# Attention scores in one 96-row contraction instead of two 128-row ones, with three small steps of attention moved from VectorE to GpSimd

### What is the reference?

```python
def _L1_gnn_ref(h, adj, Wq, bq, Wk, bk, Wv, bv, Wo, bo):
    q = split_heads(h @ Wq.T + bq)
    k = split_heads(h @ Wk.T + bk)
    v = split_heads(h @ Wv.T + bv)
    scale = 1.0 / np.sqrt(D_HEAD)
    scores = jnp.einsum('bhqd,bhkd->bhqk', q, k) * scale
    mask = (adj == 0)[None, None, :, :]
    scores = jnp.where(mask, -jnp.inf, scores)
    attn = jax.nn.softmax(scores, axis=-1)
    out = jnp.einsum('bhqk,bhkd->bhqd', attn, v)
    out = out.transpose(0, 2, 1, 3).reshape(b, n, D_MODEL)
    return out @ Wo.T + bo
x = _layernorm(x + _L0_gnn_ref(...), axis=-1)   # message passing
x = _layernorm(x + _L1_gnn_ref(...), axis=-1)   # attention, as above
x = _layernorm(x + _L2_gnn_ref(...), axis=-1)   # graph attention
x = _layernorm(x + _L3_gnn_ref(...), axis=-1)   # attention, as L1
```

### What does the change do?

- The three products of a head's scores now stand above each other in 96 contraction rows: `q_stack` holds high, high, low of q and `k_stack` high, low, high of k, so that one matmul does what two did.
- To fill them, each graph has 24 transfers of 64 KB (3 slots x 4 blocks, for q and for k) in place of 4 of 128 KB and 8 of 64 KB.
- GpSimd no longer copies k; it takes over the spreading of reciprocals, the normalisation and the low part of the attention output. The zeroing of `qz` at the start is gone.

```diff
-        k_low_sb = sb("k_low_sb", [P, DT, N], F32R)
-        qz = [sb(f"qz{i}", [P, HG, 2, DT, N], F32R) for i in range(2)]
+        q_stack = [sb(f"q_stack{i}", [P, HG, DT, N], F32R) for i in range(2)]
+        k_stack = [sb(f"k_stack{i}", [P, HG, DT, N], F32R) for i in range(2)]
...
+                def stack(dst, a, slot, src, done):
+                    sp.dma_start(dst[slot * DH:(slot + 1) * DH, a].bitcast(F32).rearrange("p t n -> p (t n)"),
+                                 src[a * DH:(a + 1) * DH].bitcast(F32).rearrange("p t n -> p (t n)")
+                                 ).then_inc(done, 16)
+
+                def stack_q(g):
+
                     sp.wait_ge(S["q_low"], g.count(1, 1))
                     part(sp)
                     wait(sp, S["scores_ps"], g.count(H, -H))
                     for a in range(HG):
-                        rows_a = slice(a * DH, (a + 1) * DH)
-                        beside = slice((a ^ 1) * DH, ((a ^ 1) + 1) * DH)
-                        sp.dma_start(qz[g.par][rows_a, a].bitcast(F32).rearrange("p a t n -> p (a t n)"),
-                                     q_parts[rows_a].bitcast(F32).rearrange("p a t n -> p (a t n)")
-                                     ).then_inc(self.qz_ready[g.par], 16)
-                        sp.dma_start(qz[g.par][beside, a, HIGH].bitcast(F32).rearrange("p t n -> p (t n)"),
-                                     q_parts[rows_a, HIGH].bitcast(F32).rearrange("p t n -> p (t n)")
-                                     ).then_inc(self.qz_ready[g.par], 16)
-
-                def mix_k(g):
+                        stack(q_stack[g.par], a, 0, q_parts[:, HIGH], self.q_stacked[g.par])
+                        stack(q_stack[g.par], a, 1, q_parts[:, HIGH], self.q_stacked[g.par])
+                        stack(q_stack[g.par], a, 2, q_parts[:, LOW], self.q_stacked[g.par])
+
+                def stack_k(g):
 
                     sp.wait_ge(S["k_low"], g.count(1, 1))
-                    sp.wait_ge(S["k_copied"], g.count(1, 1))
                     for a in range(HG):
-                        rows_a = slice(a * DH, (a + 1) * DH)
-                        beside = slice((a ^ 1) * DH, ((a ^ 1) + 1) * DH)
-                        sp.dma_start(k_mixed[g.par][beside, a % 2].bitcast(F32).rearrange("p t n -> p (t n)"),
-                                     k_low_sb[rows_a].bitcast(F32).rearrange("p t n -> p (t n)")
-                                     ).then_inc(self.k_mixed_ready[g.par], 16)
+                        stack(k_stack[g.par], a, 0, k_parts[:, HIGH], self.k_stacked[g.par])
+                        stack(k_stack[g.par], a, 1, k_parts[:, LOW], self.k_stacked[g.par])
+                        stack(k_stack[g.par], a, 2, k_parts[:, HIGH], self.k_stacked[g.par])
...
                 def step(g):
+                    if g.has(-1):
+                        recip_rows(g + -1)
                     if g.has(1):
                         self.pool_residual(pool, g + 1, [bias_o[self.L][:]] * NT)
-                        k_copy(g + 1)
                     if g.has(-2):
                         self.pool_rstd(pool, g + -2)
+                        self.pool_normalize(pool, g + -2)
+                    if g.has(-1):
+                        o_low(g + -1)
                 return step
...
                     if h == 0:
-                        pe.wait_ge(self.qz_ready[g.par], g.turns(32 * HG, 32 * HG))
-                        pe.wait_ge(self.k_mixed_ready[g.par], g.turns(16 * HG, 16 * HG))
+                        pe.wait_ge(self.q_stacked[g.par], g.turns(48 * HG, 48 * HG))
+                        pe.wait_ge(self.k_stacked[g.par], g.turns(48 * HG, 48 * HG))
                     wait(pe, S["max_ready"], g.count(H, h - 1))
                     for qt in range(NT):
-                        for i in range(2):
-                            last = nc.tensor.matmul(ps[:, BANK_S + h % 2, qt * N:(qt + 1) * N],
-                                                    qz[g.par][:, a, i, ot, qt * P:(qt + 1) * P],
-                                                    k_mixed[g.par][:, a % 2, ot, :], start=(i == 0), stop=(i == 1))
+                        last = nc.tensor.matmul(ps[:, BANK_S + h % 2, qt * N:(qt + 1) * N],
+                                                q_stack[g.par][0:3 * DH, a, ot, qt * P:(qt + 1) * P],
+                                                k_stack[g.par][0:3 * DH, a, ot, :], start=True, stop=True)
                     last.then_inc(S["scores_ps"], 1)
...
                 def q_high(g):
                     act.wait_ge(S["q_ps"], g.count(1, 1))
                     p = g + -1
-                    wait(act, self.qz_ready[p.par], p.turns(32 * HG, 32 * HG))
+                    wait(act, self.q_stacked[p.par], p.turns(48 * HG, 48 * HG))
                     biased(q_parts[:, HIGH], BANK_PROJ, bias_q[self.L], S["q_high"])
 
                 def k_high(g):
                     act.wait_ge(S["k_ps"], g.count(1, 1))
-                    biased(k_mixed[g.par][:, 0], BANK_PROJ + 1, bias_k[self.L], S["k_high"])
+                    p = g + -1
+                    wait(act, self.k_stacked[p.par], p.turns(48 * HG, 48 * HG))
+                    biased(k_parts[:, HIGH], BANK_PROJ + 1, bias_k[self.L], S["k_high"])
...
-                        if h == 5 and before:
-                            o_low(g + -1)
                         if h == 6 and g.has(2):
                             self.dve_xt_low(dve, g + 2)
-                        if h == 7 and g.has(-2):
-                            self.dve_normalize(dve, g + -2)
                 return step
```

More of the change, by code:

```diff
@@ L162, in graph_layers_kernel @@
         mj_high, mj_low = k_mixed[1], q_parts
+        k_parts = k_mixed[0]
         deg_b = o_t
@@ L211, in graph_layers_kernel @@
         bias_product = sem("bias_product")
-        qz_zeroed = sem("qz_zeroed")
         prepared = sem("prepared")
@@ L270, in prep_gpsimd @@
             nc.gpsimd.memset(minus_half[:], -0.5).then_inc(consts_ready, 1)
-            for i in range(2):
-                nc.gpsimd.memset(qz[i][:].bitcast(F32).rearrange("p a b c d -> p (a b c d)"), 0.0).then_inc(qz_zeroed, 1)
             for i, (high, low, col, n) in enumerate(columns):
@@ L454, in pool_rstd, with pool_normalize @@
                                         ).then_inc(self.s["rstd_ready"], 1)
-            def dve_normalize(self, dve, g):
-                dve.wait_ge(self.s["rstd_ready"], g.count(1, 1))
-                wait(dve, self.stored[g.par], g.turns(16))
+            def pool_normalize(self, pool, g):
+                pool.wait_ge(self.s["rstd_ready"], g.count(1, 1))
+                wait(pool, self.stored[g.par], g.turns(16))
+                part(pool)
                 for nt in range(NT):
-                    last = nc.vector.tensor_scalar(y_out[:, g.par, nt * D:(nt + 1) * D], self.y(g)[:, nt, :],
+                    last = nc.gpsimd.tensor_scalar(y_out[:, g.par, nt * D:(nt + 1) * D], self.y(g)[:, nt, :],
                                                    mean_var[:, nt, 0:1], rstd[:, nt:nt + 1],
@@ L620, in __init__ @@
             def __init__(self, L):
-                super().__init__(L, ["q_ps", "k_ps", "v_ps", "q_high", "q_low", "k_high", "k_copied", "k_low", "v_ready",
+                super().__init__(L, ["q_ps", "k_ps", "v_ps", "q_high", "q_low", "k_high", "k_low", "v_ready",
                                      "scores_ps", "max_ready", "exp_ready",
@@ L627, in __init__ @@
                                      "o_ready", "o_high", "o_low"])
-                self.qz_ready = [sem(f"L{L}_qz_ready{p}") for p in range(2)]
-                self.k_mixed_ready = [sem(f"L{L}_k_mixed_ready{p}") for p in range(2)]
+                self.q_stacked = [sem(f"L{L}_q_stacked{p}") for p in range(2)]
+                self.k_stacked = [sem(f"L{L}_k_stacked{p}") for p in range(2)]
             def sync(self, sp):
                 S = self.s
-                def spread_q(g):
-                    if g.is_number(0):
-                        sp.wait_ge(qz_zeroed, 2)
+                def stack(dst, a, slot, src, done):
[3 more added lines that the diff above has]
+                def stack_q(g):
                     sp.wait_ge(S["q_low"], g.count(1, 1))
@@ L668, in step @@
                     if g.has(1):
-                        spread_q(g + 1)
-                        mix_k(g + 1)
+                        stack_q(g + 1)
+                        stack_k(g + 1)
                     if g.has(-2):
@@ L676, in gpsimd, with recip_rows, o_low @@
                 S = self.s
-                def k_copy(g):
-                    pool.wait_ge(S["k_high"], g.count(1, 1))
+                def recip_rows(g):
+                    pool.wait_ge(S["recip_ready"], g.count(1, 1))
+                    wait(pool, S["recip_t_ps"], g.count())
                     part(pool)
-                    nc.gpsimd.tensor_copy(k_mixed[g.par][:, 1].rearrange("p t n -> p (t n)"),
```

(26 more changed lines are left out.)

### Where does the old version spend its time?

The page is one execution under the profiler, slowest core; times in us unless marked ns, Lnnn a source line. Parts: engine busy times, 40 slices in busy tenths (PEclk is TensorE's granted clock), DMA queues, the critical chain, the costliest instruction groups (busy, mean ns, idle before and its releaser), DMA issues.

```text
span 1467.1 us, 40955 instructions
## 1 busy us (share of the span) xinstructions
PE 1380.2 (94%) x11768; PEld 1246.7 (85%) x11768; DVE 1237.5 (84%) x4289; ACT 1098.5 (75%) x3315; POOL 332.4 (23%) x658
## 2 busy tenths in 40 slices
PE   5999979999999999999689998799999999999996
PEld 4888878989899898989588887689888898989985
DVE  6888758888988899888768887589888988898887
ACT  3444468888888888888567775688888888888885
POOL 5555511111211111111012223111112111121110
PEclk9999989999999999999989999899999999999999
DMA  4333343334333343333112222433334333433331
GB/s 140 108 113 111 101 99 87 102 88 100 98 88 100 92 101 93 93 93 93 51 73 100 101 100 79 106 90 95 95 96 99 90 100 88 101 97 87 99 89 49
DMA packets 87601, 138.87 MB, mean 95 GB/s; under 512 B 18289, under 2 KB 38385, under 8 KB 87537
## 3 DMA queue, kind: packets, MB, share of 16 engines
q1 hardware_dynamic: 87536, 138.09, 34.8%
HBM read 12.20 MB, written 8.39 MB: 14 GB/s over the span
## 4 chain that ended last, share of the span: by engine, by line
PE 81%; DVE 8%; issue 5%; ACT 2%; DMA 1%; SPq 1%; DVEq 1%; POOL 1%; POOLq 0%; ACTq 0%
PE ps L237 34%; PE ps L733 16%; PE ps L743 16%; PE ps L758 9%; PE ps L403 3%; PE ps L772 2%; DVE stats L434 1%; DVE probs L1137 1%; DVE probs_t L1192 1%; DVE probs_t L1146 1%; PE ps L1063 1%; ACT probs L846 1%; DMA x_res<-y_out 0%; DMA x_in<-x_res 0%; DVE mean_var L442 0%
## 5 line engine op out<-in xcount | busy, mean ns | idle before, releaser
L846 ACT ACTIVATE probs<-probs,neg_max 128x256 f32<-128x256 f32 x1024 | 510.3, 502 | 59.2 <-DVE neg_max L924 55.9
L924 DVE CUSTOM_DVE_ANT_0 probs<-ps,mask 128x256 f32<-128x256 f32 x1024 | 391.0, 419 | 73.2 <-PE ps L733 68.9
L733 PE MATMUL ps<-k_mixed,qz 128*128 128x256 f32 x2048 | 347.5, 292 | 19.2 <-DMA x_res<-y_out 17.8
L743 PE MATMUL ps<-ident,probs 128*128 128x128 f32 x2048 | 315.2, 276 | 2.4 <-ACT probs L846 2.2
L733 PEld LDWEIGHTS ps<-k_mixed,qz 128*128 128x128 f32 x2048 | 281.1, 192 | 20.6 <-DMA x_res<-y_out 18.2
L743 PEld LDWEIGHTS ps<-ident,probs 128*128 128x128 f32 x2048 | 231.1, 140 | 57.9 <-issue 51.0
L854 ACT ACTIVATE probs_t<-ps 128x512 f32<-128x512 f32 x256 | 152.0, 594 | 121.9 <-PE ps L743 121.9
L932 DVE COPY probs_t<-ps 128x512 f32<-128x512 f32 x256 | 176.3, 688 | 42.2 <-PE ps L743 39.3
L846 ACT ACTIVATION_READ_ACCUMULATOR probs<-probs,neg_max 128x1 f32 x1024 | 196.0, 191 | 0.0
L682 POOL CAST k_mixed<-k_mixed 128x512 fp32r<-128x512 f32 x64 | 39.1, 611 | 651.0 <-ACT k_mixed L822 651.0
L758 PE MATMUL ps<-probs_t,v_sb 128*32 128x256 f32 x2048 | 137.0, 384 | 16.2 <-issue 11.2
(11 more groups left out here) (185 smaller groups left out, 3486.2 us busy)
## 6 DMA issues: line engine op xcount, KB each, us to landing
qz<-q_parts SPq DMA_DIRECT2D x256, 128.0 KB, 2.4
x_res<-y_out SPq DMA_DIRECT2D x96, 256.0 KB, 2.3
x_in<-x_res SPq DMA_DIRECT2D x96, 256.0 KB, 2.3
qz<-q_parts SPq DMA_DIRECT2D x256, 64.0 KB, 2.0
k_mixed<-k_low_sb SPq DMA_DIRECT2D x256, 64.0 KB, 2.0
x_in<-in_x SPq DMA_DIRECT2D x32, 256.0 KB, 2.8
out_y<-y_out SPq DMA_DIRECT2D x32, 256.0 KB, 2.2
x_res<-in_L_gnn_W SPq DMA_DIRECT2D x3, 256.0 KB, 4.8
```

The lines of the kernel that those rows point to most:

```text
L733: last = nc.tensor.matmul(ps[:, BANK_S + h % 2, qt * N:(qt + 1) * N], qz[g.par][:, a, i, ot, qt * P:(qt + 1) * P], k_mixed[g.par][:, a % 2 ...
L743: last = nc.tensor.transpose(ps[:, BANK_PT + h % 2, kt * N + qt * P:kt * N + (qt + 1) * P], probs[:, h % 4, qt, kt * P:(kt + 1) * P], iden ...
L846: last = nc.scalar.activation(probs[:, h % 4, qt, :], probs[:, h % 4, qt, :], ACT.Exp, bias=neg_max[:, g.par, j:j + 1], scale=-1.0, accum_ ...
L924: last = nc.vector.tensor_tensor_reduce(probs[:, h % 4, qt, :], ps[:, BANK_S + h % 2, qt * N:(qt + 1) * N], mask[:, qt, :], -SCALE, HIGHES ...
```

### How long did it take before?

| what | value |
|---|---|
| timed runs | 1467.96, 1470.79, 1470.17 us |
| span of the profiled execution (its own time is given by no other figure) | 1467.1 us |
| busy TensorE, VectorE, ScalarE, GpSimd | 1380.2 (94%), 1237.5 (84%), 1098.5 (75%), 332.4 us (23%) |
| chain that ended last | TensorE 81%, VectorE 8% |
| score matmuls, line 733 | 2048, 347.5 us busy |
| granted TensorE clock, 1000 to 1300 us | 1.00 |
| TensorE, VectorE, ScalarE, GpSimd busy from 1000 to 1300 us | 296.1, 268.4, 251.4, 52.3 us |
| VectorE: low part of the output (L956), normalisation (L460), spreading of reciprocals (L941) | 0.69 us once, 0.73 and 0.62 us for two, for each graph |
| share of the 16 DMA engines, 1000 to 1300 us | 0.39 |

### Faster or slower?

The kernel now needs 33.5% more time.

The kernel takes 1962.63 us (median of 4 runs, 1956.87 to 1964.89) where it took 1470.48 us beside them: the ratio is 1.335, 95% interval 1.3324 to 1.3376, or 492 us more.

What follows compares the result with a forecast made beforehand. The prediction took the closed loop through SyncE's 24 issues as the bound: 5.9 + 23 x 0.62 + 2.0 = 22.2 us a step, 62 steps x 5.7 = +353 us, plus two openings of some 6 us: 1835 us, range 1750 to 1930.

Steps and rivals of the forecast that it cites:

- this loop: In attention, head 0's scores, next projection and 24 issues form a closed circle; period goes from 16.5 to 22.2 us.
- its part for the issues: On SyncE's queue, 24 issues one after another: 23 x 0.62 us to the start of the last.
- the head of the loop: From head 0's scores to the first q issue, with the next graph's projection behind those scores: 5.9 us.
- could add to it: On TensorE, a lower granted clock after the idle gaps could lengthen the time; no size given.
- TensorE's wait: In attention, TensorE with 14.6 us of work waits about 7 us a graph for the k transfers.
- The smaller terms: On SyncE's queue, 23 x 0.62 us for issues and 2.0 us from the last issue to its landing.
- where the layers open and end: Two openings of the pipeline add some 6 us each.
- The matmuls saved: On TensorE, one score matmul for two saves about 0.24 us a head, 1.9 us a graph, 123 us over 64 graphs.
- has room for them: GpSimd can take three steps from VectorE, freeing about 2 us a graph on an engine that was not the bound.
- The strongest other side: Issues under about 0.37 us each fit the loop under TensorE's work, saving 123 us: 1347 us; faster given 0.04.

### Why was the prediction right in direction and mechanism, and too low?

**The cause of the loss.** The change fills its stacks with 24 small transfers a graph, issued one by one on SyncE's queue, each of which holds the queue for 0.63 us, at any of the sizes tried (q's twelve issues took 7.49 us at 32 KB each, 7.50 us at 64 KB; six of 128 KB took 3.7 us). With half the issues and the same bytes the kernel took 1466.1 us; with the same issues and half the bytes 1956.0 us; as changed 1962.6 us. That TensorE's work does not hide them is due to a loop: head 0's scores of a graph wait for its last transfer, the q projection of the next graph stands behind those scores on TensorE, and the transfers of the next graph wait for that projection. Two buffers for the stack do not open it: TensorE waited 5.7 us for the last transfer in nearly every step. The prediction named this loop and priced it at 22.2 us a step, where 23.97 were measured; its part for the issues was right (forecast 14.3 us from the first issue to the start of the last, measured 14.5).

The Trainium skill, page "SBUF — State Buffer", section "The DMA setup-cost knee", has a fixed cost of some 2 us per transfer, mostly completion, with a smaller setup of about 50 ns and a few hundred ns. The trace agrees on the sum (2.0 us from the start of an issue to its landing); what it adds is that SyncE's share, 0.63 us here, is serial over all transfers of this queue, while the landings overlap.

**The step of the prediction that failed: the head of the loop.** It was taken as 5.9 us from head 0's scores to the first issue, from a trace in which TensorE never idled, and a lower clock was mentioned as something that "could add to it" with no price. Behind each idle gap of nearly 6 us the granted clock is 0.54, about the lower level of 1.2 GHz, and the three groups of matmuls at the start of the loop (scores, transposes, q's projection) take 4.02 us, where they take 2.35 at a granted clock of 1.00; the head took 7.26 us. With 44 unread matmuls in the gap the clock stayed at 1.00, the head fell to 5.48 us, the step from 23.97 to 22.07 us, and the kernel from 1962.6 to 1871.1 us. So the lower clock is 1.8 us of the head, and this is the term that the sum lacked. That 22.07 lies so near the 22.2 forecast is partly luck: at the full clock the head is 0.4 us shorter than forecast (its 5.9 us held the scores of the kernel before, which take 0.24 us more), and the rest of the loop 0.3 us longer.

TensorE's wait was put at about 7 us and was 5.7 us: from 1300 to 1900 us TensorE was busy for 17.2 us a step, part of it at the lower clock, and not for the 14.6 us forecast.

The Trainium skill, page "TensorE: Matmul & The Clock Gate", section "HAM oscillation — how this bites in real kernels", describes a kernel in which a wait for a transfer makes the matmuls of every tile start at the lower clock. This trace agrees: granted clock 0.54 in the 4 us behind the wait, 1.00 later in the step, and low again at the next wait. It should have been a term of the sum.

**The smaller terms.** From the first issue to the start of the last went 14.50 us, forecast 14.3; the last landed 1.98 us after its issue started, forecast 2.0; and 0.23 us from that landing to the start of the scores was left out. Together: 7.26 + 14.50 + 1.98 + 0.23 = 23.97 us, against 5.9 + 14.3 + 2.0 = 22.2, and 1.4 of the 1.8 us between them is the head. Over 62 steps the difference is 110 of the 128 us by which 1835 fell short; the rest lies where the layers open and end: 492 less 62 x 7.44 is about 31 us, of which the sum had 12.

**What else is in the head.** The prediction put the 5.9 us down to the projection standing behind the scores. The projection ends 4.0 us into the step, but ScalarE starts on it 1.3 us later: in its order the copy of transposed probabilities comes first, and that copy waits for the transposes behind head 1's scores. It is the same order in the kernel before. What the loop would gain with q taken first was not tried.

**The matmuls saved.** It was said that one matmul in place of two saves 0.24 us a head, and that if issues were free the kernel would take 1347 us. The first holds: head scores take 0.24 to 0.25 us at the full clock, 0.48 before. The second does not. With half the issues the wait for the transfers was gone and the kernel still took 1466.1 us, 16.3 us a step, not 14.6. TensorE's own work is not the next bound: the chain of waits then runs for about 5 us of each step through VectorE's fixed order (maxima, k's low part, statistics, `o_t`), TensorE waits 0.55 us a step for `o_t`, and about 0.35 us for GpSimd.

**The steps moved to GpSimd.** The prediction held that GpSimd "has room for them". It has room (44% busy from 1000 to 1300 us with the moves alone), but not in time: with the moves alone, in the kernel of before, it took 1504.5 us, 35 us more; and with half the issues, taking the moves back brought 1466.1 down to 1427.8 us, which is 38 of the 119 us missing there against 1347. The low part of the output ends about 0.1 us before the output projection that waited for it starts, and stands behind a normalisation of 2.44 us (0.73 on VectorE). In the change as measured this cost is hidden: with the moves undone and the stacking kept the kernel took 1958.3 us, against 1962.6 with them, and the intervals of the two ratios overlap.

**The strongest other side.** The prediction said that with issues under about 0.37 us each the loop would fit under TensorE's work and the whole 123 us be saved. By its own terms 0.37 us is only where the step equals the 16.5 us of before (5.9 + 23 x 0.37 + 2.0 = 16.4); to fit under 14.6 us it takes 0.29. Neither was near: an issue for the stacks took 0.63 us from one start to the next. And the run with half the issues shows that the 123 us would not have come even then.

**What stays open.** What makes up the 81 us that are missing with half the issues and the steps on VectorE was not tried; that it is VectorE's order is read from the chain and argued. Nor was issuing from a second queue tried, nor a stack filled by fewer transfers with every block in its right slot: the run with half the issues has the right amount of work but not the right scores.

### What carries over to other kernels?

Price a transfer by what it holds the issuing queue as well as by its landing, and multiply by the count: 24 x 0.63 us is a stage of its own, and here transfers of 128 KB cost the queue no more than those of 32 KB. Then close the loop: if what waits for the transfers stands, on an in-order engine, ahead of what produces the next ones, the step is the sum of the whole circle, and a second buffer does not shorten it. And when a forecast makes TensorE idle for several microseconds, price the matmuls behind the gap at the lower clock; here avoiding it gave back 92 of the 492 us, and 1.9 us in each steady step. An engine with idle time can still deliver late: look at what stands ahead in its order, not at its busy share.

### What did the runs show of the hardware that was not expected?

- The time to issue a transfer did not depend on its size from 32 to 128 KB (32 rows of 1, 2 or 4 KB): 0.62 to 0.63 us each. It is not one price for every transfer: the store of 256 KB (128 rows) held the same queue for 0.38 us, the load of 256 KB for 0.56 us.
- A normalisation of 128x256 with two scalars per row takes 1217 ns on GpSimd and 410 ns on VectorE, 3.0 times as long; the subtraction of 128x512 takes 1274 ns and 692 ns, 1.8 times.
- 5.3 us of matmuls whose result nobody reads, put before a wait, shortened the kernel by 91.5 us.
